# Depthwise-branch mixer on 8 cores: new order ahead of the gate, masks made on chip, biases added to the branches, fourth group turned after the gate

**Profiler page.** How to read it: one execution, slowest core, us unless ns; L and a number is a source line. 1 busy time by engine, 2 the same in 40 slices (tenths; PEclk the granted TensorE clock), 3 DMA queues, 4 the chain that set the end, 5 groups by cost and what they waited for, 6 DMA issues and landing times.

```text
span 70.6 us, 1339 instructions; the slowest of 8 cores (69.6 to 70.6 us)
## 1 busy us (share of the span) xinstructions
PE 63.7 (90%) x438; PEld 61.0 (86%) x438; DVE 47.8 (68%) x105; ACT 40.2 (57%) x102; POOL 30.0 (43%) x54
## 2 busy tenths in 40 slices
PE   4998999959999999599999999999999689999910
PEld 4997999949998999399997989999999489999900
DVE  3480870848833397999961605999999998078970
ACT  5970396217799999944442377799999900000000
POOL 6991000830998927998930000699920000000000
PEclk9999999999999999999999999999999999999999
DMA  0869999999999999998935520039047719400331
GB/s 2 290 106 265 218 268 341 356 254 340 364 299 358 327 285 337 328 319 197 316 139 129 167 76 0 0 101 223 24 113 231 303 72 371 158 0 0 149 111 37
DMA packets 4998, 14.07 MB, mean 199 GB/s; under 512 B 896, under 2 KB 1536, under 8 KB 4736
## 3 DMA queue, kind: packets, MB, share of 16 engines
q1 hardware_dynamic: 4992, 14.00, 64.1%
HBM read 11.90 MB, written 2.10 MB: 198 GB/s over the span
## 4 chain that ended last, share of the span: by engine, by line
PE 44%; DVE 24%; DMA 10%; issue 8%; SPq 6%; POOL 4%; ACT 1%; DVEq 0%; POOLq 0%
PE ps L1090 32%; DVE x_own L854 14%; DMA rows<-x_rows_dram 10%; PE ps L963 7%; SPq L379 3%; DVE x_own L878 3%; DVE xn L709 2%; POOL scale L569 2%; DVE bn L661 2%; POOL strips L586 1%; POOL strips L582 1%; PE ps L973 1%; SPq L388 1%; SPq L387 1%; SPq L367 1%
## 5 line engine op out<-in xcount | busy, mean ns | idle before, releaser
L1090 PE MATMUL ps<-bands,xT 128*128 128x192 f32 x256 | 47.5, 330 | 0.8 <-DVE x_own L854 0.8
L1090 PEld LDWEIGHTS ps<-bands,xT 128*128 128x128 f32 x256 | 40.9, 189 | 1.2 <-issue 1.1
L854 DVE SCALAR_TENSOR_TENSOR x_own<-ps,wt,x_own 128x512 f32<-128x512 f32 (+2 forms) x18 | 10.2, 572 | 3.1 <-PE ps L1090 2.6
L963 PE MATMUL ps<-pack_a_sb,xn 128*128 128x128 f32 x72 | 10.6, 274 | 0.8 <-DVE xn L709 0.8
L492 ACT ACTIVATE mix<-y_own,bmix,wt 128x64 f32<-128x64 f32 x32 | 10.7, 426 | 0.0
L633 POOL TENSOR_TENSOR x_own<-x_own,bmix 128x512 f32<-128x512 f32 (+2 forms) x6 | 6.9, 1188 | 8.8 <-DVE bmix L843 8.8
L963 PEld LDWEIGHTS ps<-pack_a_sb,xn 128*128 128x128 f32 x72 | 8.6, 140 | 1.6 <-DVE xn L709 1.1
L661 DVE BATCH_NORM_STATS2 bn<-rows 128x6 f32<-128x512 f32 x12 | 8.1, 686 | 2.8 <-DMA rows<-x_rows_dram 2.8
L353 ACT COPY xT<-ps 128x512 f32<-128x512 f32 (+1 forms) x14 | 7.2, 525 | 2.6 <-PE ps L963 2.3
L854 DVE SCALAR_TENSOR_TENSOR x_own<-y_own,wt,x_own 128x512 f32<-128x512 f32 x8 | 8.2, 1031 | 0.1
L1099 PE MATMUL ps<-ones_sb 128*128 128x128 f32 x42 | 6.6, 326 | 1.0 <-POOL ones_sb L558 1.0
(11 more groups left out here) (80 smaller groups left out, 52.4 us busy)
## 6 DMA issues: line engine op xcount, KB each, us to landing
rows<-x_rows_dram SPq DMA_DIRECT2D x7, 512.0 KB, 9.4
bands<-bands_dram SPq DMA_DIRECT2D x16, 168.0 KB, 4.4
bands<-bands_dram SPq DMA_DIRECT2D x16, 132.0 KB, 5.1
x_own<-x_tiles_dram SPq DMA_DIRECT2D x2, 1024.0 KB, 9.6
out_dram<-x_own SPq DMA_DIRECT2D x7, 256.0 KB, 2.6
rows<-x_rows_dram SPq DMA_DIRECT2D x2, 256.0 KB, 2.8
pack_g_sb<-pack_g_dram SPq DMA_DIRECT2D x1, 333.5 KB, 12.4
pack_b_sb<-pack_b_dram SPq DMA_DIRECT2D x1, 215.0 KB, 6.1
```

The lines of the kernel that those rows point to most:

```text
L854: return nc.vector.scalar_tensor_tensor(own, branch(u, k), wt[:, k:k + 1], own, ALU.mult, ALU.add)
L963: last = nc.tensor.matmul(ps[:, bank, n * P:(n + 1) * P], xn[:, group, at:at + WIN], ident[:, :], start=True, stop=True, is_transpose=True)
L1090: ins = nc.tensor.matmul(out[:, half, :, :, :], xT[:, c, 2 * BC * role:2 * BC * role + P], rhs, start=(role == 0), stop=(role == 1))
```

**Starting point.**

| what | us |
|---|---|
| median of 3 runs (lowest, highest) | 72.29 (71.95, 72.99) |
| the profiled execution, its own time | 72.38 |
| its span on the slowest core | 70.6 |
| spans of the eight cores | 69.6 to 70.6 |
| mean granted TensorE clock, as a share of 2.4 GHz | 0.997 to 1.000 |

**Computes.**

```
x: (32, 128, 32, 32) float32
v = group_norm(x, 32 groups of 4 channels, eps 1e-5)
x3, x5, x7 = depthwise convs of v, 3x3, 5x5, 7x7 (zero padded), plus biases
g = mean over pixels of (w_pw @ concat(x3, x5, x7) + b_pw)
weights = softmax(w_a2 @ mish(w_a1 @ g + b_a1) + b_a2)     # 3 per image
out = x + weights[0]*x3 + weights[1]*x5 + weights[2]*x7
```

**Modification.** The constant packs for means, identity and masks are no longer loaded: GpSimd and VectorE make these tables. `tap_sel` is cut from 150 to 86 columns and, with the taps, loaded first. Octet 0 of the bands comes in two quads, and octet 1 ahead of row sets 2 and 3. The `reach` matmuls run before the first turns, in two parts instead of three. GpSimd computes the products per kernel size, adds the biases to the evicted branches, and ScalarE adds the mixed bias to `x_own` for the late units. The statistics, turns of group 1 and gate steps have new places between the matmuls; group 3 is turned in pairs 16 to 18 instead of 13 to 15.

```diff
@@ constants and banks
-RW = NF + 1
+FW = TAPS + NK
...
-REACH_BANKS = (3, 7, 5)
-REACH_PARTS = (slice(0, 3), slice(3, 6), slice(6, 8))
+REACH_BANKS = (3, 7)
+REACH_PARTS = (slice(0, 5), slice(5, 8))
...
-    "pack_a": (("group_mean", P, P), ("ident", P, P)),
-    "pack_b": (("tap_sel", TAP_ROWS, NK * RW), ("w_taps", TAP_ROWS, C), ("im_mask", P, BC), ("chan_mask", P, RC),
-               ("same_image", P, P)),
+    "pack_t": (("tap_sel", TAP_ROWS, FW), ("w_taps", TAP_ROWS, C)),
...
@@ SyncE
+            def load_first_bands():
+
+                sp.wait_ge(bands_zeroed[0], zeroings[0])
+                for q, landed in enumerate((first_bands_in, bands_in[0])):
+                    for o, (lo, hi) in enumerate(REACHED):
+                        sp.dma_start(bands[o:P:OCT, 0, q, lo:hi, :].rearrange("p w x -> p (w x)"),
+                                     t[f"bands{o}"][:, 0, q, :]).then_inc(landed, 16)
...
+            sp.dma_start(packs["pack_t"][0:TAP_ROWS, :], t["pack_t"][0:TAP_ROWS, :]).then_inc(taps_in, 16)
             load_rows(0)
-            sp.dma_start(packs["pack_a"][:, :], t["pack_a"][:, :]).then_inc(pack_a_in, 16)
-            sp.dma_start(packs["pack_b"][:, :], t["pack_b"][:, :]).then_inc(pack_b_in, 16)
-            load_bands(0)
+            load_first_bands()
             load_rows(1)
+            load_bands(1)
             load_rows(2)
             load_rows(3)
-            load_bands(1)
             load_rows(4)
...
@@ ScalarE
+                act.wait_ge(own_biased, u + 1)
+                nc.scalar.activation(mix[:, first:first + n, :], branch(u, 0), ACT.Copy, scale=wt[:, 0:1]).then_inc(weighed, 1)
+
+            def add_bias(u):
+
+                first, n = UNITS[u]
+                for piece, (begin, end) in enumerate(X_PIECES):
+                    if begin <= first < end:
+                        act.wait_ge(x_in[piece], 16)
                 act.wait_ge(bias_mixed, BMIX)
                 for c in range(2 * first, 2 * (first + n)):
                     at = c % 2 * SPX
-                    last = nc.scalar.activation(mix[:, c // 2, at:at + SPX], y_own[:, c // 2, at:at + SPX], ACT.Identity,
-                                                bias=bmix[:, c:c + 1], scale=wt[:, 0:1])
-                last.then_inc(weighed, 1)
-
-            act.wait_ge(pack_b_in, 16)
+                    x = x_own[:, c // 2, at:at + SPX]
+                    last = nc.scalar.activation(x, x, ACT.Identity, bias=bmix[:, c:c + 1])
+                last.then_inc(x_biased, 1)
...
+            zero_bands(0)
+            act.wait_ge(taps_in, 16)
             nc.scalar.copy(lane_taps[:, :, :].rearrange("t r (b c) -> t r b c", c=RC),
                            w_taps.rearrange("t (r c) -> t r c", c=RC).unsqueeze(2)
                            .broadcast_to((TAP_ROWS, NR, BC, RC))).then_inc(taps_spread, 1)
+            zero_bands(1)
+            reach_part(0)
+            reach_part(1)
             place(0, 0)
             place(0, 2)
             place(0, 4)
-            reach_part(0)
-            reach_part(1)
-            reach_part(2)
             act.wait_ge(scale_spread, 1)
             nc.scalar.copy(strip_scale[:, :], ps[:, GATE_BANK, 480:480 + RC]).then_inc(scale_copied, 1)
             evict(0)
@@ -510,23 +538,23 @@
             evict(2)
             corners(0)
             evict(3)
-            row_sums(0)
             place(1, 0)
             evict(4)
+            row_sums(0)
             place(1, 2)
+            evict(5)
+            place(1, 4)
+            evict(6)
             row_sums(1)
             row_means()
-            evict(5)
-            place(1, 4)
+            evict(7)
             row_squares(0)
-            evict(6)
+            evict(8)
             row_squares(1)
             row_variances()
-            evict(7)
-            evict(8)
-            corners(1)
             place(2, 0)
             evict(9)
+            corners(1)
             place(2, 2)
             evict(10)
             place(2, 4)
@@ -536,31 +564,55 @@
                                  bias=b_a1[:, 0:1]).then_inc(hid_copied, 1)
             evict(11)
             evict(12)
+            evict(13)
             act.wait_ge(gate_dve, GATE_CLAMPED)
             nc.scalar.activation(gate[:, 2, :], gate[:, 1, :], ACT.Exp).then_inc(gate_act, 1)
-            place(3, 0)
-            evict(13)
-            place(3, 1)
+            evict(14)
             act.wait_ge(gate_dve, GATE_MAX)
             nc.scalar.activation(sm[:, 0:3], ps[:, GATE_BANK, 128:131], ACT.Exp, bias=sm[:, 4:5],
                                  accum_out=sm[:, 5:6]).then_inc(gate_act, 1)
-            evict(14)
+            evict(15)
+            place(3, 0)
...
+            act.wait_ge(gate_dve, GATE_WEIGHTS)
+            weigh(0)
+            place(3, 1)
             place(3, 2)
             place(3, 3)
             place(3, 4)
-            evict(15)
-            act.wait_ge(gate_dve, GATE_WEIGHTS)
-            for u in range(EVICTED_UNITS):
-                weigh(u)
+            add_bias(4)
+            weigh(1)
+            weigh(2)
+            add_bias(5)
+            weigh(3)
+            for u in range(6, len(UNITS)):
+                add_bias(u)
...
@@ GpSimd
+            pool.wait_ge(quarter_set, 1)
+            blocks = group_mean[:, :].rearrange("p (b j) -> p b j", j=GROUP)
+            nc.gpsimd.affine_select(blocks, quarter[:, :].rearrange("p (b j) -> p b j", j=GROUP),
+                                    [[-GROUP, P // GROUP], [0, GROUP]], ALU.is_ge, 0.0, base=0,
+                                    channel_multiplier=1).then_inc(group_step, 1)
+            pool.wait_ge(group_step, 1)
+            nc.gpsimd.affine_select(blocks, blocks, [[GROUP, P // GROUP], [0, GROUP]], ALU.is_ge, 0.0, base=GROUP - 1,
+                                    channel_multiplier=-1).then_inc(group_step, 1)
+            pool.wait_ge(ones_set, 1)
+            nc.gpsimd.affine_select(ident[:, :], ones[:, :], [[-1, P]], ALU.is_equal, 0.0, base=0,
+                                    channel_multiplier=1).then_inc(ident_set, 1)
+            images = same_image[:, :].rearrange("p (i b) -> p i b", b=BC)
+            nc.gpsimd.affine_select(images, ones[:, :].rearrange("p (i b) -> p i b", b=BC), [[0, STRIPS], [-RC, BC]],
+                                    ALU.is_ge, 0.0, base=0, channel_multiplier=1).then_inc(image_step, 1)
...
+                y = y_own[:, first:first + n, :].rearrange("p u (kc x) -> p (u kc) x", x=SPX)
+                bias = b_own[:, first:first + n, :, :].rearrange("p u k c -> p (u k c)")
+                nc.gpsimd.tensor_tensor(y, y, bias.unsqueeze(2).broadcast_to((P, n * NK * 2, SPX)), ALU.add).then_inc(own_biased, 1)
+
+            scales(0)
...
-            scales(0)
             scales(1)
             strip_halves(0, slice(2, 4))
             strip_tree(0, NJ)
+            scales(2)
             middle(0)
             strip_halves(1, slice(0, 2))
-            scales(2)
             products(0)
             strip_halves(1, slice(2, 3))
             strip_tree(1, DVE_STRIPPED.start)
             middle(1)
             products(1)
             scales(3)
-            for u in range(EVICTED_UNITS, len(UNITS)):
-                add_bias(u)
+            for u in range(EVICTED_UNITS):
+                bias_evicted(u)
...
@@ VectorE
+            def mask_channels():
+
+                dve.wait_ge(ident_set, 1)
+                nc.vector.tensor_reduce(chan_mask[:, :], ident[:, :].rearrange("p (b c) -> p c b", c=RC), AX.X,
+                                        ALU.add).then_inc(chan_masked, 1)
...
+            nc.vector.memset(quarter[:, :], 1.0 / GROUP).then_inc(quarter_set, 1)
+            nc.vector.memset(bands[:, 0, 0, :, :].rearrange("p w x -> p (w x)"), 0.0).then_inc(bands_zeroed[0], 1)
+            nc.vector.memset(xn[:, :, 0:PAD * W], 0.0).then_inc(xn_zeroed, 1)
+            nc.vector.memset(xn[:, :, PAD * W + PIX:XN_LEN], 0.0).then_inc(xn_zeroed, 1)
             row_stats(0)
             aggregate(0)
+            mask_channels()
             negate_means(0)
             take_mean_off()
             deviations(0)
             place(0, 1)
             place(0, 3)
-            row_stats(1, (0,))
             variances(0)
-            row_stats(1, (1,))
+            spread_scale()
+            row_stats(1)
             aggregate(1)
-            spread_scale()
-            row_stats(2, (0,))
             negate_means(1)
             deviations(1)
+            row_stats(2, (0,))
+            variances(1)
             row_stats(2, (1,))
-            variances(1)
-            row_stats(3, (0,))
             normalise(1)
-            row_stats(3, (1,))
+            row_stats(3)
             aggregate(2)
-            place(1, 1)
-            place(1, 3)
             negate_means(2)
             deviations(2)
+            place(1, 1)
+            variances(2)
+            place(1, 3)
+            normalise(2)
+            normalise(3)
             row_stats(6)
```

(158 more changed lines are left out.)

69 lines of the change are left out of this document (34 added, 35 removed).

**After the run.** New time over old: 1.163, so slower.

| what | before | after |
|---|---|---|
| median of 4 runs (lowest, highest), us | 72.36 (71.95, 72.99) | 83.89 (83.82, 84.54) |
| ratio, 95% interval | | 1.163 (1.146 to 1.179) |
| the profiled execution, its own time | 72.38 | 84.54 |
| span of its slowest core | 70.6 | 82.8 |
| spans of the eight cores | 69.6 to 70.6 | 77.7 to 82.8 |

The kernel became 16% slower, where 4% faster was forecast.

A forecast was written before the change was run, and what follows sets the result against it. The prediction took TensorE to bound the kernel, almost without gaps. Gains of 0.2 + 0.9 + 0.5 + 2.4 = 4.0 us, less 0.8 us of new waits, net 3.2 us, took 72.3 to 69.1 us, range 67.8 to 71.3.

The forecast's parts named there:

- The start gives 1.1 us: Ahead of the first convolution: 0.2 us from an earlier first mean, 0.9 us from reach matmuls that now come first.
- The reach part inside pair 0 goes, 0.5 us: Inside pair 0: the late reach part disappears, saving about 0.5 of its 0.68 us.
- Three waits of 0.8 us go: On TensorE: scale computed ahead of the strips, group 2's variance earlier, unit 4 added earlier; 2.4 us saved.
- 0.8 us of new waits from row set 2: Before group 1's turns: sets 2, 3 land behind octet 1; half of set 2's statistics precede the variance; 0.8 us lost.
- The tail stays 3.2 us: After the last convolution: the adds and stores still take 3.2 us.
- The rival: GpSimd's bias adds take 21 us, slow VectorE's adds, free banks of pairs 20 to 23 late; 74.0 us; slower 0.05.

**Why the prediction was wrong.**

**The main cause.** The change added a 128x1536 bias add per unit on GpSimd, four in all, right behind the scales and so beside the gate. Each takes 2.8 us, and three short VectorE instructions on the gate's way, `scaled_mask`, `means` and `bmix`, could not end while one ran: 0.23, 0.36 and 0.26 us became 2.58, 2.75 and 2.84 us. TensorE, whose order is fixed, idled 4.8 us at the gather and then ran at a granted clock of 0.50 to 0.53 (1.2 GHz) until 56 us, 3.4 us more. With the four adds cut into 16 and nothing else altered, the kernel took 77.9 us instead of 83.9; with TensorE kept busy through that wait and the adds left long it took 80.8 us. The Trainium skill, "SBUF — State Buffer", section "Who interferes with whom", says that a VectorE instruction with two SBUF inputs, or in a two-port mode, and a GpSimd instruction that reads SBUF share a read port, and that the later one waits for the whole of the other. The traces agree: held instructions lasted 2.6 to 2.8 us beside adds of 2.8 us, and 0.65 to 0.82 us beside adds of 0.83 us; beside adds of 128x128, 0.44 us each, `means` took 0.38 us against 0.36. `chan_means`, with one input in PSUM, took its usual 0.18 us while a long add ran. That it is the port, and not something else between instructions that both read SBUF, no run here separates; that the length of the adds makes the hold is shown.

**The second cause.** ScalarE's row sums and squares were put behind the copy-outs of pairs 5 to 8, and with them the first copy of group 2's turns. The third turn waited 2.0 us for it, on all cores, and on four of the eight the clock fell behind that wait too (0.56 and 0.57, 1.7 us, on the slowest core). With the passes back in their old places and nothing else altered the kernel took 81.0 us; with this and the 16 adds 74.6 us (73.3 to 75.8), by the ratio 1.8% over the kernel before (1.1 to 2.5). With the loads in the old order as well it took 73.3 us, 1.0% over (0.6 to 1.3).

Point by point:

- *The start gives 1.1 us* (0.2 from the constants made on chip, 0.9 from reach matmuls that run first). Wrong: the first convolution started at 11.42 us instead of 11.52 on the slowest core, and between 11.3 and 12.2 on the others. The reach matmuls behind the turns did go, but ten of their records now stood ahead of the first mean, which came at 7.48 us instead of 6.74, and the last copy of group 0 ended at 11.37 us instead of 10.66. The taps, loaded first, also delayed row set 0: its statistics began at 5.74 us instead of 3.42. With the taps loaded behind row set 0 its statistics began at 3.42 us again, but the reach matmuls then waited for the taps, and the start was no earlier. The forecast moved matmuls without asking what they and the first mean would now wait for.
- *The reach part inside pair 0 goes, 0.5 us.* Right; its 0.68 us are not in the new timeline.
- *Three waits of 0.8 us go.* They did, the one for the scale, the one for the bank, and the one of group 2's first turn for VectorE. But group 2's third turn now waits 2.0 us for ScalarE's copy. The forecast read the old wait by the engine it named, VectorE, and did not follow ScalarE's own queue past it.
- *0.8 us of new waits from row set 2.* The mechanism was right: the wait for `xn` was up to 2.8 us, by core, and no core had it in any kernel with the old load order. It was sized too small: 1.9 us on the slowest core and 1.7 us more by the clock behind it.
- *The tail stays 3.2 us.* Right, and group 3's turns in pairs 16 to 18 brought no wait.
- *The rival: the adds over the evicted branches take 21 us and free the banks late, 74.0 us.* It looked at the right instructions in the wrong place. They took 11.1 us, and no bank was late. This is the step that failed: the sum had no term for the adds ahead of the gate, although the kernel before already had the sign of it. VectorE's adds of 128x512 from SBUF took 1031 ns there in the mean, with GpSimd at work beside most of them; the same adds took 748 ns in the changed kernel, where none ran beside them. The 572 ns that the forecast set against 1031 is no such pair: it is the mean of three sizes of add from PSUM, of which the 128x512 one takes 749 ns.
- *No term for the clock.* The kernel before never left full clock, its waits being 0.8 us. Of the 12.2 us more span on the slowest core, 6.8 us are clock, an estimate from the granted clock of the windows behind waits of 1.9, 2.0 and 4.8 us.

What stays open: without the two causes and with the old loads, the kernel was still about 1% slower than before, not 4% faster. Its first convolution starts at 11.6 to 12.6 us by core (median 12.1) against 11.3 to 12.3 us (median 11.5) in the kernel before, which is 0.6 us, nearly all of that 1%; what else the change gained, the waits of 0.9 us at the gather, 0.6 us for group 2's copy and 0.4 us for `hid` may have taken. None of these was taken out by itself. Biases in the old form, with everything else of the change, were not tried.

**What to carry to other kernels.**

Before a long GpSimd instruction is put beside a chain of short VectorE ones, look at whether both read SBUF operands that can collide: here the price was up to one full GpSimd instruction for each VectorE one, so cut the long one, but not too fine (48 pieces took 21 us, 16 took 13.7, 4 took 11.1), or put it where no one waits. When TensorE runs a fixed order, one late operand costs its wait and then the clock; behind these waits of 2.0 and 4.8 us the half clock cost the slowest core another 1.7 and 3.4 us. A pass moved behind a paced instruction in an in-order queue takes everything behind it along.

**What the hardware showed that was not expected.**

- Two VectorE instructions in a row were each held by a GpSimd add of their own: `scaled_mask` ended at 46.01 us and `means` at 48.86, one add apart, though the adds were queued back to back. VectorE did not get through with both in between.
- Not every 2 us wait costs the clock. With 48 adds and the old loads, all eight cores had the same 2.0 us wait for the copy and the same 2.1 us wait for a bank, and their mean clocks were from 0.934 to 1.000, their spans from 72.9 to 78.3 us. Over all cores of the profiled executions, the granted clock fell to half behind each of the 24 waits of 4.6 to 4.8 us, behind 20 of the 48 of 2.0 us for the copy, behind 12 of the 16 of 2.1 us for a bank, behind the three of 1.9 us and the one of 2.5 us for `xn`, and behind none of 1.8 us or less. In the changed kernel one core had a wait of 2.8 us for `xn` and kept its clock. The Trainium skill, "TensorE: Matmul & The Clock Gate", section "HAM oscillation — how this bites in real kernels", describes waits for data that drop the array to half clock; these traces agree, for the waits just named.
- An 82 KB load ahead of row set 0 delayed the statistics of that set by 2.3 us on the slowest core, five times the 0.45 us that its issue takes. With this load moved behind row set 0 and nothing else altered, they began at 3.4 to 3.9 us by core instead of 5.9 to 7.0.
